# Attention output kept transposed and normalised on GpSimd, and routing that projects it without turning

### What does this kernel compute?

```python
# x: 2 sequences x 2048 tokens x 256; 16 heads of 64, 4 key/value heads
q, k = rope(x @ Wq), rope(x @ Wk)
v = x @ Wv
probs = softmax(where(causal, q @ k.T / 8, -1e30))      # each head, 2048 x 2048
out = (probs @ v) joined over the heads                  # 4096 tokens x 1024
x3 = layernorm(x + out @ Wo)
logits = x3 @ gate_w.T                                   # routing: top 8 of 64 experts
```

### Which lines change?

The output of attention stays transposed. ScalarE still takes `ps_o`, now into one of two `folding` buffers. GpSimd copies the lower half down to partitions 0 to 63, adds the halves, and multiplies by the reciprocal sums; TensorE's `fold` and VectorE's `normalise` are gone. Since the sums now lie along the columns, the reciprocals of a unit go to memory and come back spread over 64 partitions (`r_scr`, `rspread`), two DMAs for each unit. The result is stored as 64 rows of 512 columns into `attn_T`. Routing loads blocks of `attn_T` that are already in the layout for the projection, so `turn_attn` and `take_attn` are gone.

```diff
-        rinv = sb("rinv", [P, BANDS, BAND, 1])
-        folding = sb("folding", [P, CW])
-        ostage = sb("ostage", [P, QT, HD])
+        rinv = sb("rinv", [P, NU, 2, BAND])
+        rspread = sb("rspread", [HD, NU, P * 2 * BAND])
+        folding = sb("folding", [P, 2, CW])
+        folded = sb("folded", [HD, CW])
+        ostage = sb("ostage", [HD, 2, CW])
...
+                        sp.wait_ge(r_done.sem, r_done.at(hx, 2 * k + 2))
+                        sp.dma_start(r_scr[k], rinv[:, k, :, :].rearrange("p x j -> p (x j)")).then_inc(r_out.sem, 16)
+                        sp.wait_ge(r_out.sem, r_out.at(hx, 16 * (k + 1)))
+                        sp.dma_start(rspread[:, k, :], r_scr[k:k + 1].rearrange("o p x -> o (p x)").to_broadcast((HD, P * 2 * BAND))
+                                     ).then_inc(r_ld.sem, 16)
...
-                            sp.wait_ge(t_out.sem, t_out.at(hx, fold_use(k, short) + 1))
-                            sp.dma_start(attn_view[:, bass.ds(first[s], BAND), bass.ds(col, HD)],
-                                         ostage[:, BAND * s:BAND * (s + 1), :]).then_inc(o_out[s].sem, 16)
+                            sp.wait_ge(o_done.sem, o_done.at(hx, 2 * k + short + 1))
+                            sp.dma_start(attn_T[bass.ds(row, HD), bass.ds(first[s], CW)], ostage[:, short, :]
+                                         ).then_inc(o_out[short].sem, 16)
...
-            def fold(hx, k, short):
-
-                t = fold_use(k, short)
-                pe.wait_ge(o_ev.sem, o_ev.at(hx, 2 * k + short + 1))
-                pe.wait_ge(t_out.sem, t_out.at(hx, t - 1))
-                for j in range(BAND):
-                    last = nc.tensor.matmul(ps_t[:, t % 2, j * HD:(j + 1) * HD], folding[:, j * P:(j + 1) * P], idn_2[:, :],
-                                            start=True, stop=True)
-                last.then_inc(f_done.sem, 1)
...
-                        if v == FOLD[k]:
-                            fold(hx, k, 0)
...
-                    fold(hx, k, 1)
...
+            def head_queries(hx, k):
+                after(s_done.sem, s_done.at(hx, (k + 1) * STEPS))
+                for n in (2 * k, 2 * k + 1):
+                    queries(hx + 1, n)
+
+            def fold(hx, k, short):
+                n = 2 * k + short
+                after(o_ev.sem, o_ev.at(hx, n + 1))
+                after(o_done.sem, o_done.at(hx, n))
+                nc.gpsimd.tensor_copy(folded[:, :], folding[HD:P, short, :]).then_inc(o_low.sem, 1)
+                after(o_low.sem, o_low.at(hx, n + 1))
+                nc.gpsimd.tensor_tensor(folded[:, :], folding[0:HD, short, :], folded[:, :], ALU.add).then_inc(o_sum.sem, 1)
+                after(o_sum.sem, o_sum.at(hx, n + 1))
+                after(r_ld.sem, r_ld.at(hx, 16 * (k + 1)))
+                after(o_out[short].sem, o_out[short].at(hx, 16 * k))
+                nc.gpsimd.tensor_tensor(ostage[:, short, :].rearrange("d (j p) -> d j p", j=BAND),
+                                        folded[:, :].rearrange("d (j p) -> d j p", j=BAND),
+                                        rspread[:, k, :].rearrange("d (p x j) -> d x j p", x=2, j=BAND)[:, short, :, :],
+                                        ALU.mult).then_inc(o_done.sem, 1)
...
+                fold(head, 1, 1)
+                with pool.Fori(1, GROUP - 1) as j4:
+                    inner = pool.snap(g * GROUP + j4)
+                    for k in range(NU):
+                        head_queries(inner, k)
+                        fold(inner, k, 0)
+                        fold(inner, k, 1)
...
             def take(hx, k, short):
                 n = 2 * k + short
                 act.wait_ge(pv_done.sem, pv_done.at(hx, band_end(k, UNITS[k][short])))
-                act.wait_ge(f_done.sem, f_done.at(hx, n))
-                nc.scalar.activation(folding[:, :], ps_o[:, :], ACT.Copy).then_inc(o_ev.sem, 1)
+                act.wait_ge(o_sum.sem, o_sum.at(hx, n - 1))
+                nc.scalar.activation(folding[:, short, :], ps_o[:, :], ACT.Copy).then_inc(o_ev.sem, 1)
...
-            def normalise(hx, k, short):
-                s, n, t = UNITS[k][short], 2 * k + short, fold_use(k, short)
-                dve.wait_ge(f_done.sem, f_done.at(hx, n + 1))
-                dve.wait_ge(r_done.sem, r_done.at(hx, n + 1))
-                dve.wait_ge(o_out[s].sem, o_out[s].at(hx - 1))
-                nc.vector.tensor_tensor(ostage[:, BAND * s:BAND * (s + 1), :],
-                                        ps_t[:, t % 2, 0:BAND * HD].rearrange("p (n d) -> p n d", n=BAND),
-                                        rinv[:, s, :, :].to_broadcast((P, BAND, HD)), ALU.mult).then_inc(t_out.sem, 1)
+                dve.wait_ge(r_out.sem, r_out.at(hx - 1, 16 * (k + 1)))
+                nc.vector.reciprocal(rinv[:, k, short, :], total[:, s, :]).then_inc(r_done.sem, 1)
...
-                        if v == FOLD[k]:
-                            normalise(hx, k, 0)
...
-                    normalise(hx, k, 1)
...
             def load(t):
                 rows, slot = slice(t * P, (t + 1) * P), t % SLOTS
-                sp.dma_start(at[:, slot, :], attn[rows, :]).then_inc(in_ld[slot].sem, 16)
+                sp.dma_start(at[:, slot, :, :], attn_T[:, rows].rearrange("(b p) t -> p b t", p=P)).then_inc(in_ld[slot].sem, 16)
...
-            def turn_attn(t):
+            def out_proj(t):
                 s = t % SLOTS
                 pe.wait_ge(in_ld[s].sem, in_ld[s].at(t // SLOTS))
-                for g in range(2):
-                    if t:
-                        pe.wait_ge(at_ev.sem, at_ev.at(t - 1, g + 1))
-                    for j in range(4):
-                        b = 4 * g + j
-                        last = nc.tensor.transpose(ps_t[:, g, j, :], at[:, s, b * P:(b + 1) * P], idn[:, :])
-                    last.then_inc(at_tr.sem, 1)
-
-            def out_proj(t):
-                pe.wait_ge(at_ev.sem, at_ev.at(t))
                 if t >= 2:
                     pe.wait_ge(sum3.sem, sum3.at(t - 2))
                 for b in range(AB):
-                    last = nc.tensor.matmul(ps_o[:, t % 2, 0:DM], aT[:, b, :], w_o[:, b, :], start=b == 0, stop=b == AB - 1)
+                    last = nc.tensor.matmul(ps_o[:, t % 2, 0:DM], at[:, s, b, :], w_o[:, b, :], start=b == 0, stop=b == AB - 1)
...
         def _(act):
-            def take_attn(t):
-                if t:
-                    act.wait_ge(op_ps.sem, op_ps.at(t - 1))
-                for g in range(2):
-                    act.wait_ge(at_tr.sem, at_tr.at(t, g + 1))
-                    nc.scalar.activation(aT[:, 4 * g:4 * g + 4, :], ps_t[:, g, :, :], ACT.Copy).then_inc(at_ev.sem, 1)
...
-    attn = scratch("attn", (TOKENS, HEADS * HD))
+    r_scr = scratch("r_scr", (2, P, 8))
+    attn_T = scratch("attn_T", (HEADS * HD, TOKENS))
```

More of the change, by code:

```diff
@@ L1315, in attention_first_loads, with attention @@
     load_values(sp, front, v_scr, 0, 0)
-def attention(nc, q_scr, k_scr, v_scr, ident, causal, attn, xs, front, route_front, Wo):
+def attention(nc, q_scr, k_scr, v_scr, r_scr, ident, causal, attn_T, xs, front, route_front, Wo):
     BAND = 4
@@ L1337, in attention @@
     PER = NU * STEPS
-    FOLD = [CB * (long + 1) + 2 for long, short in UNITS]
-    TURNS = STEPS + 2
+    TAKE = [CB * (long + 1) + 1 for long, short in UNITS]
     BLOCKS = sum(BAND * s + j + 1 for s in UNITS[0] for j in range(BAND))
@@ L1350, in attention @@
     NHEADS = BATCH * HEADS
-    HALF = HD // 2
     NGROUPS = BATCH * KV
-    assert STEPS % RING == 0 and STEPS % SLOTS == 0 and TURNS % 2 == 0
-    attn_view = attn.rearrange("(n p) d -> p n d", p=P)
+    assert STEPS % RING == 0 and STEPS % SLOTS == 0 and STEPS % 2 == 0
     def blocks(s, j, c):
@@ L1365, in place @@
         return start + kb
[L1367 to L1372, removed]
     def chunk(k, v, lead):
@@ L1394, in attention @@
         idn_r = sb("idn_r", [P, P], F32R)
-        idn_2 = sb("idn_2", [P, HD])
         mask = sb("mask", [P, P])
@@ L1432, in attention @@
         pv_done = tally("pv_done", PER, 1)
-        f_done = tally("f_done", 2 * NU, 1)
+        o_low = tally("o_low", 2 * NU, 1)
+        o_sum = tally("o_sum", 2 * NU, 1)
+        o_done = tally("o_done", 2 * NU, 1)
         exp_done = tally("exp_done", PER, 1)
@@ L1436, in attention @@
         o_ev = tally("o_ev", 2 * NU, 1)
-        t_out = tally("t_out", NU * TURNS, 1)
+        t_out = tally("t_out", PER, 1)
         cmax = tally("cmax", PER)
@@ L1441, in attention @@
         r_done = tally("r_done", 2 * NU, 1)
-        o_out = [tally("o_out%d" % s, 16, 1) for s in range(BANDS)]
-        NCONST = 4
+        r_out = tally("r_out", 16 * NU, 1)
+        r_ld = tally("r_ld", 16 * NU)
+        o_out = [tally("o_out%d" % short, 16 * NU, 1) for short in range(2)]
+        NCONST = 2
         def band_end(k, s):
@@ L1457, in _ @@
         def _(sp):
-            for dst, src in ((idn[:, :], ident), (mask[:, :], causal), (idn_2[0:HD, :], ident[0:HD, 0:HD]),
```

(83 more changed lines are left out.)

### What did one profiled run look like?

One profiled execution on the slowest core, in us unless ns is written; L12 is line 12 of the kernel. 1 busy time (PEld: TensorE's weight loads), 2 busy tenths in 40 slices (PEclk: granted clock), 3 DMA queues, 4 the chain that ended last, 5 costly groups with the idle time before them and its releaser, 6 DMA issues. The chain is left out here.

```text
span 4914.1 us, 82249 instructions
## 1 busy us (share of the span) xinstructions
PE 4375.7 (89%) x20280; PEld 3077.8 (63%) x20311; DVE 3433.2 (70%) x7334; ACT 2814.4 (57%) x6629; POOL 1757.2 (36%) x1411
## 2 busy tenths in 40 slices
PE   7888888789999979999999999999966549999996
PEld 3333333356666568888888888888855437777775
DVE  7999999934434878888888888888844443333336
ACT  7777777522221068888888888888833224444441
POOL 5989989700100021212121221212135553333330
PEclk8999999999999989999999999999987769999999
DMA  1000000021102530202112021202044425554548
GB/s 44 13 13 13 13 27 9 9 87 57 47 17 82 178 102 26 53 26 52 42 44 53 26 52 28 58 26 53 26 155 143 143 97 155 155 157 152 157 138 344
DMA packets 305965, 377.40 MB, mean 77 GB/s; under 512 B 123200, under 2 KB 236608, under 8 KB 300240
## 3 DMA queue, kind: packets, MB, share of 16 engines
q1 hardware_dynamic: 232784, 257.37, 17.3%
q0 software_dynamic: 26112, 73.44, 4.2%
q10 hardware_dynamic: 46944, 45.16, 3.4%
HBM read 223.07 MB, written 152.76 MB: 76 GB/s over the span
## 5 line engine op out<-in xcount | busy, mean ns | idle before, releaser
L1739 DVE TENSOR_TENSOR probsT<-ps_t,probsT 128x512 fp32r<-128x512 f32 (+3 forms) x1280 | 779.5, 609 | 137.8 <-ACT probsT L1679 116.2
L1679 ACT ACTIVATE probsT<-ps_t 128x512 fp32r<-128x512 f32 (+3 forms) x1280 | 686.6, 536 | 256.1 <-PE ps_t L1527 231.3
L1671 ACT ACTIVATE probs<-ps_s,negm 128x512 f32<-128x512 f32 (+3 forms) x1297 | 812.5, 627 | 28.1 <-DVE negm L1732 27.1
L1539 PE MATMUL ps_o<-probsT,vbuf 128*128 128x512 f32 (+3 forms) x2560 | 815.8, 402 | 6.8 <-ACT folding L1685 6.3
L1514 PE MATMUL ps_s<-kbuf,qbuf 128*128 (+1 forms) x2602 | 768.7, 380 | 57.8 <-ACT probs L1671 31.5
L1719 DVE TENSOR_REDUCE pmax<-ps_s 128x1 f32<-128x512 f32 (+3 forms) x1301 | 777.6, 600 | 47.3 <-PE ps_s L1514 23.0
L1527 PE MATMUL ps_t<-idn,probs 128*128 128x128 f32 x4352 | 694.8, 275 | 13.8 <-DVE probsT L1739 13.8
L527 POOL TENSOR_TENSOR dBx<-u,b_all 128x1024 f32<-128x1024 f32 x255 | 612.4, 2414 | 96.5 <-DVE h L623 66.8
L1527 PEld LDWEIGHTS ps_t<-idn,probs 128*128 128x128 f32 x4352 | 517.3, 141 | 135.3 <-DVE probsT L1739 40.9
L1514 PEld LDWEIGHTS ps_s<-kbuf,qbuf 128*128 128x128 f32 x2602 | 445.3, 189 | 177.9 <-issue 63.9
L1622 POOL CAST qbuf<-room_a 128x512 fp32r<-128x512 f32 x132 | 83.1, 630 | 1264.6 <-DMA room_a<-q_scr 754.1
(11 more groups left out here) (275 smaller groups left out, 6982.7 us busy)
## 6 DMA issues: line engine op xcount, KB each, us to landing
room_b<-xs ACTq DMA_DIRECT2D x294, 136.0 KB
room_a<-q_scr SPq DMA_DIRECT2D x528, 64.0 KB
room_c<-y SPq DMA_DIRECT2D x32, 1024.0 KB, 8.2
room_a<-W_guT SPq DMA_DIRECT2D x64, 384.0 KB
q_scr<-rot SPq DMA_DIRECT2D x64, 256.0 KB, 2.9
attn<-ostage SPq DMA_DIRECT2D x128, 128.0 KB
at<-attn SPq DMA_DIRECT2D x32, 512.0 KB
room_a<-W_downT SPq DMA_DIRECT2D x64, 192.0 KB
```

The source lines that it names most:

```text
L1539: last = nc.tensor.matmul(ps_o[:, lo:], vbuf[:, kb, :, :], probsT[:, g % SLOTS, part, lo:], start=kb == 0 and part == 0, stop=kb == BAND * ...
L1671: nc.scalar.activation(probs[:, k, at:at + n, :], ps_s[:, u % RING, 0:n * P], ACT.Exp, bias=negm[:, tile, :], accum_out=sums[:, s, j, c:c ...
L1679: nc.scalar.activation(probsT[:, g % SLOTS, 0, lo:], ps_t[:, t % 2, lo:], ACT.Copy).then_inc(high_t.sem, 1)
L1739: nc.vector.tensor_tensor(probsT[:, g % SLOTS, 1, lo:], ps_t[:, t % 2, lo:], probsT[:, g % SLOTS, 0, lo:].bitcast(F32), ALU.subtract).then ...
```

### What were the times without the change?

| what | value |
|---|---|
| device time, median of 3 | 4921.86 us (4920.17 to 4923.34) |
| span of the profiled execution | 4914.1 us |
| granted TensorE clock, mean | 0.959 |
| attention, first to last fold on TensorE | 1794.2 to 3573.9 us |
| TensorE busy, whole span | 4375.7 us (89%) |
| VectorE busy | 3433.2 us (70%) |
| ScalarE busy | 2814.4 us (57%) |
| GpSimd busy | 1757.2 us (36%) |
| `folding` taken by ScalarE | 128 times, 596 ns median |
| fold's matmuls | 1024 records, 275 ns median |

### What was expected?

Attention's steps keep TensorE, ScalarE and VectorE nearly in balance, with the gain at the folds; GpSimd's indirect stores pace routing. The terms gave 4922 - 99 + 4 - 5 = 4822 us; predicted 4825 us, between 4785 and 4870.

### What happened to the run time?

The kernel now needs 1.8% less time.

| | before | after |
|---|---|---|
| device time, median | 4921.01 us (4 runs, 4915.97 to 4923.34) | 4828.79 us (4 runs, 4827.4 to 4829.04) |
| ratio, 95% interval | 1 | 0.9815 (0.9801 to 0.9829) |
| span of the profiled execution | 4914.1 us | 4825.6 us |
| first to last take of `folding` | 1779.4 us | 1694.1 us |
| last take to last indirect store of routing | 458.8 us | 452.0 us |

What follows compares the result with a forecast made beforehand.

Steps and rivals of the forecast that it cites:

- 0.85 us at each unit's end: Attention, end of each unit: without TensorE's fold the next unit's first turn starts earlier, taking 0.85 us off each unit.
- 0.7 us for the fold inside the unit: Attention, short triangular blocks: of the 1.10 us that TensorE's fold takes inside a unit, 0.7 us was counted as gain.
- the sum for attention: Attention: gains at both folds of each unit, 64 units x 1.55 us, were to save 99 us.
- lies in the same gaps and adds nothing of its own: Attention, at the folds: removing VectorE's multiply of 422 ns was to give no gain beyond that from TensorE's fold.
- GpSimd's new work is free: Attention: GpSimd's folds, about 3.5 us each, 14 us in a 56 us head, were to lengthen only the stage's end.
- The strongest way to slower: Attention: 448 us of GpSimd memory traffic slows VectorE operations beside it, total about 4957 us; held unlikely, slower overall 0.05.
- 135 us: Attention: time added if VectorE operations took a third longer while GpSimd's new work runs.
- The reciprocals' two DMAs have half a unit to land.: Attention, each unit: the two DMAs carrying the reciprocals were given half a unit to arrive; no time was added for them.
- saves only the start of it, about 5 us: Routing: GpSimd's indirect stores set the pace, so removing turns and takes saves about 5 us at its start only.
- by about 4 us: End of attention: GpSimd's added fold work was to lengthen the stage's end by about 4 us.
- the prediction's own sum of 4822 us: Whole kernel: 4922 - 99 + 4 - 5 = 4822 us, from attention's gain, its longer end and routing's start.

### Why was the prediction right, and which of its terms were off?

The prediction said 4825 us, between 4785 and 4870; measured were 4828.8 us. It had the mechanism: what the change takes away in attention is TensorE's fold, which stood in TensorE's order between ScalarE's take of the finished output and the next turn of blocks, while the steps themselves stay as they are.

**The main cause.** With TensorE's fold put back alone, at its two old places in each unit and without VectorE's multiply, attention grew by 86.4 us, to 1780.5 us from first to last take, against 1779.4 us before the change; the time went back to 0.9989 of the kernel before. With the fold's waits alone, without its matmuls, it grew by 11.8 us. So most of the gain, 74.6 of the 86.4 us, comes only with the fold's own matmuls. They held the next turn back by 0.85 us at a unit's end (from the fold's start at 2530.37 us to the turn's at 2531.22 us in the trace of the kernel before), while ScalarE waited for that turn. Of each of 128 folds 0.53 to 0.78 us show in the time. The fold that was put back did not take one of the two banks from the turns, as the old one did, so the use of the banks is not what cost.

**0.85 us at each unit's end: 0.78 measured.** ScalarE's wait for the next unit's first blocks fell from 1.71 to 0.93 us in the timeline. The forecast of this term let the turn start 0.84 us behind the start of the take; in the timeline it was 0.90 us, where it had been 1.66.

**0.7 us for the fold inside the unit: 0.61 and 0.53 measured,** in the first and the second unit of a head. The 0.7 was an estimate from one place, where the fold is 1.10 us long, counted for all. Together the terms made 99 us of what were 85.3: the sum for attention was 14 us too large.

**VectorE's multiply "lies in the same gaps and adds nothing of its own".** This holds: with TensorE's fold back and the multiply still away, attention was as long as before the change (1780.5 and 1779.4 us), so the fold alone accounts for all 85 us. Without the fold those gaps are not all free. A VectorE operation of 0.41 us at the same places, with one input from SBUF, cost 10.1 us for 52 us of work.

**GpSimd's new work is free.** Right for this kernel: a fold took 3.49 us against 3.5 forecast, and no stretch of any head is longer than the median by more than 0.03 us. The reason is narrower than given. With that work doubled the time rose by 1.13% of the kernel before, not because operations beside it became longer (the subtraction stayed at 609 ns) but because TensorE waited for the next head's queries in 14 of 32 heads, the first two of each group of four behind the first group. GpSimd prepares them, but at the first head of a group it sat idle for 13.12 us until they landed: SyncE, in order, loads them only after it has stored the late fold's result. The strongest way to slower that the prediction named, VectorE slowed by GpSimd's traffic, is refuted for the operations that this kernel has; the one that was near is the order of folds, stores and loads. Its price, 135 us for operations a third longer beside 448 us of work, should have been 149 us, which bears on nothing here.

**"The reciprocals' two DMAs have half a unit to land."** At most folds they had landed. At the first fold of each group's first head, behind the first group (7 of 128 folds), GpSimd's multiply waited 2.5 to 3.3 us for them. It cost nothing, as no stretch of these heads is longer than the others.

**Removing routing's turns "saves only the start of it, about 5 us", and the work on GpSimd lengthens the end of attention "by about 4 us": this step failed, at small cost.** From the last take to the first indirect store it took 39.5 us before and 41.0 us after, so start and end together gave +1.5 us and not -1. The stretch from the first to the last indirect store of routing, held fixed by the prediction, fell from 419.3 to 411.0 us. With routing's turns on TensorE and takes on ScalarE put back it was 416.3 us, and from attention's last take to the last store it was as long as before, 458.8 us. Idle time of GpSimd that ended on "issue", for which the profile shows no releaser, was read as a pace that only GpSimd sets, and that was too strong. How the turns reach the stores is open: runs with the same routing differ by up to 11 us in this stretch.

The sum closes: -85.3 in attention, -6.8 from the last take to the last store, +2.8 for a later first take and +0.8 behind routing make -88.5, the difference of the two spans (4914.1 and 4825.6 us). The two errors had opposite signs, 14 us too much in attention and some 6 too little in routing, and the stated 4825 us lies 3 us above the prediction's own sum of 4822 us, without a reason given. That the total came within 4 us is in part luck.

### What carries over to other kernels?

When three engines are in balance in the steady step, look for the gain at the seams. A short operation that stands in front of the one that the others wait for can show almost whole in the time: here TensorE's fold at a unit's end held the next turn back by 0.85 us, and 0.78 us came off. An operation of 0.41 us on VectorE at the same places cost 10.1 us over 128 of them, 0.08 us each. Moving work to an idle engine is free only while everything behind it keeps its deadlines. Check the most crowded moment (here a group's edge), not the mean share, and check too which loads wait in the DMA queue behind the store of its result. And size a term at each of its places: 0.85 and 0.7 from one place each were 0.78, 0.61 and 0.53.

### What did the runs show of the hardware?

In these traces a VectorE operation with both inputs in SBUF was held up by a GpSimd add, subtraction or multiply in flight. The multiply of 128x256 took 0.42 us by itself and 1.30 us when it started 0.27 us behind GpSimd's add of 64x512, ending 0.29 us after it; over 128 of them the median was 817 ns and the longest 1455. In all 87 cases in which it started while such a GpSimd operation ran, it ended 0.28 to 0.29 us after it. GpSimd was held up as well: its add, at most 1287 ns long in the changed kernel, took up to 1542 ns with the multiply beside it. A VectorE reduction of the same size with one SBUF input stayed between 407 and 411 ns in all 128 places, and the kernel's own subtraction, with one input in PSUM, kept its 0.69 us beside the same GpSimd work.

The Trainium skill, "SBUF — State Buffer", section "Who interferes with whom", states that a VectorE instruction with two SBUF inputs contends with a GpSimd instruction that reads SBUF, and that one with at most one SBUF input outside the two-port modes does not. The traces agree in both halves (817 ns median against 409 ns). By that rule, the trace agrees, GpSimd's new work could be free here because VectorE's operations in attention have at most one input in SBUF.
